# Reordered setup loads, a shorter last batch and another split of work in the last node stage of a graph network kernel

**Trace summary.** The page is one execution under the profiler, slowest core; times in us unless marked ns, Lnnn a source line. Parts: engine busy times, 40 slices in busy tenths (PEclk is TensorE's granted clock), DMA queues, the critical chain, the costliest instruction groups (busy, mean ns, idle before and its releaser), DMA issues. The chain is left out here.

```text
span 11637.0 us, 171809 instructions
## 1 busy us (share of the span) xinstructions
PE 6675.9 (57%) x33618; PEld 5236.3 (45%) x33619; DVE 5207.9 (45%) x18753; ACT 1847.8 (16%) x7478; POOL 8063.0 (69%) x8346
## 2 busy tenths in 40 slices
PE   3455555578877775555555444444446565655656
PEld 3455555455555555555555444444433232223533
DVE  4433333377777762222223322222243333336979
ACT  2111111111111111111111000000010000001223
POOL 4777777677777767777775677777767777773055
PEclk7555555577777775555555666666655656565578
DMA  2111111100000010000000111111123333336920
GB/s 74 33 33 33 33 33 33 31 7 7 7 7 7 7 11 13 13 13 13 13 13 14 27 26 26 26 26 26 26 65 104 104 104 104 105 105 196 327 73 14
DMA packets 566275, 560.96 MB, mean 48 GB/s; under 512 B 254309, under 2 KB 332969, under 8 KB 566208
## 3 DMA queue, kind: packets, MB, share of 16 engines
q1 hardware_dynamic: 295258, 379.97, 9.8%
q0 software_dynamic: 264416, 174.74, 9.6%
q10 hardware_dynamic: 6534, 5.48, 0.2%
HBM read 332.32 MB, written 227.19 MB: 48 GB/s over the span
## 5 line engine op out<-in xcount | busy, mean ns | idle before, releaser
L925 POOL DMA_INDIRECT p4msg<-table,p4idx x1568 | 1507.0, 961 | 615.4 <-issue 477.5
L925 POOL DMA_INDIRECT p2msg<-table16b,p2idx x1568 | 1502.7, 958 | 514.1 <-issue 477.6
L925 POOL DMA_INDIRECT p3msg<-table,p3idx x1568 | 1492.7, 952 | 525.7 <-issue 477.5
L925 POOL DMA_INDIRECT p1msg<-table,p1idx x1568 | 1495.3, 954 | 505.2 <-issue 477.4
L1647 POOL DMA_INDIRECT e_msg<-table_q,e_idx x1568 | 1494.1, 953 | 488.8 <-issue 477.5
L1036 PE MATMUL p1acc<-p1msg,p1hot 128*128 x4736 | 1047.4, 389 | 953.6 <-ACT p1msg L947 798.0
L1036 PE MATMUL p3acc<-p3msg,p3hot 128*128 x4736 | 1050.3, 402 | 945.2 <-ACT p3msg L947 945.2
L1036 PE MATMUL p4acc<-p4msg,p4hot 128*128 x4736 | 940.0, 386 | 1071.9 <-ACT p4msg L950 1071.2
L1036 PEld LDWEIGHTS p1acc<-p1msg,p1hot 128*128 128x128 f32 x4736 | 1024.8, 331 | 976.8 <-issue 976.8
L1036 PEld LDWEIGHTS p3acc<-p3msg,p3hot 128*128 128x128 f32 x4736 | 1024.9, 331 | 971.1 <-issue 971.1
L1036 PEld LDWEIGHTS p4acc<-p4msg,p4hot 128*128 128x128 f32 x4736 | 895.2, 294 | 1116.8 <-issue 1116.8
(11 more groups left out here) (472 smaller groups left out, 10376.9 us busy)
## 6 DMA issues: line engine op xcount, KB each, us to landing
node_at_edge<-p1zeros SPq DMA_DIRECT2D x196, 256.0 KB
at_edge<-node_at_edge SPq DMA_DIRECT2D x196, 256.0 KB
messages<-hid SPq DMA_DIRECT2D x196, 256.0 KB, 2.3
segment_matrices<-e_seg SPq DMA_DIRECT2D x196, 256.0 KB, 2.2
f_hid<-messages SPq DMA_DIRECT2D x196, 256.0 KB
f_seg<-segment_matrices SPq DMA_DIRECT2D x196, 256.0 KB, 3.9
prefix<-f_sum SPq DMA_DIRECT2D x196, 256.0 KB, 3.9
p1msg<-table,p1idx POOLq DMA_INDIRECT x1568
```

The source lines that it names most:

```text
L925: nc.gpsimd.indirect_dma_start(msg[:, k, u, 0:gathered], None, table, bass.IndirectOffsetOnAxis(idx[:, k, u:u + 1], 0)).then_inc(gathered_ ...
```

**Timings so far.**

| what | us |
|---|---|
| time, median of 3 runs | 11640.62 |
| the profiled execution's own time | 11638.99 |
| its span | 11637.0 |
| GpSimd busy | 8063.0 (69%) |
| TensorE busy (matmul) | 6675.9 (57%) |
| VectorE busy | 5207.9 (45%) |
| ScalarE busy | 1847.8 (16%) |
| from 11200 to the end (437 us, nearly all of `n5`): VectorE busy | 409.87 |
| the same stretch: TensorE, GpSimd, ScalarE busy | 301.25, 273.08, 178.79 |
| from 0 to 105 us (the setup block): VectorE, ScalarE busy | 34.57, 5.02 |

**Reference program.**

```python
edge_index = jnp.stack([src, dst])
# L0: three GCN convolutions, self loops added, deg = segment_sum(edge_weight, dst) + 1
out = segment_sum(norm[:, None] * h[row], col, n)          # widths 16, 32, 64
x = _layernorm(x + concat([x, x4]) @ lw + lb)
# L1: per-node std dev of the gathered rows
x = _layernorm(x + std_dev(x[src] grouped by dst))
# L2: per edge: h = [x_i, x_j - x_i] @ W.T + b, batch norm over all edges, leaky, mean by dst
x = _layernorm(x + summed / max(counts, 1))
# L3 (its last layer only counts): T = einsum('ne,reo->rno', x, weights[2]), 2 x 9 relations
m0, m1 = T[rel, src] + b[rel], T[rel + 9, dst] + b[rel + 9]
hidden = segment_sum(concat([m0, m1]), concat([src, dst])) / max(cnt, 1)
x = _layernorm(x + hidden)
```

**Patch.**

- Setup: each edge array is loaded in five parts instead of three. The one-per-batch neighbour indices (`prev_i`, `next_i`) go from SyncE's queue to the head of ScalarE's, and VectorE converts dst without waiting for them. The load of `X` goes from the head of ScalarE's queue to its end, with a semaphore of its own, and ScalarE no longer waits for the weights.
- Second block: VectorE's window step is split into two parts of four and three blocks.
- Passes: the last batch gathers 3 of its 8 tiles; the last four batches stand outside the loop. The `e_` pass gets the same, with its last step outside the loop.
- `n3`: ScalarE takes the layer norm's root ahead of the relu in each step.
- `n5`: relations lie in PSUM as 8, 8 and 2 in three banks instead of 6, 6 and 6. VectorE multiplies 8 by counts, ScalarE 10.

```diff
 PAD_NODE = NPAD - 1
+LAST_TILES = -(-(N_EDGES - (NQ - 1) * EB) // P)
 SLOTS = 4
...
-            return [(lambda t: t[:, 0, :], a[0:QH * EB].rearrange("(q e) -> q e", e=EB)),
-                    (lambda t: t[0:full, 1, :], a[QH * EB:(QH + full) * EB].rearrange("(q e) -> q e", e=EB)),
-                    (lambda t: t[full:full + 1, 1, 0:rest], a[(QH + full) * EB:N_EDGES].rearrange("(q e) -> q e", q=1))]
+            cuts = (0, 96, QH), (0, 96, full)
+            parts = []
+            for h in range(HALVES):
+                for q0, q1 in zip(cuts[h], cuts[h][1:]):
+                    parts.append((lambda t, h=h, q0=q0, q1=q1: t[q0:q1, h, :],
+                                  a[(h * QH + q0) * EB:(h * QH + q1) * EB].rearrange("(q e) -> q e", e=EB)))
+            parts.append((lambda t: t[full:full + 1, 1, 0:rest], a[(QH + full) * EB:N_EDGES].rearrange("(q e) -> q e", q=1)))
+            return parts
+        EDGE_PARTS = 5
         CONSTANTS = 17
...
                     sp.dma_start(part(dst_i), a).then_inc(s_dst, 16)
-                sp.wait_ge(s_pad, 4)
-                last = ins["dst"][0:(2 * QH - 1) * EB].rearrange("(q e) -> q e", e=EB)
-                with nc.allow_non_contiguous_dma(reason="one index per batch"):
-                    sp.dma_start(prev_i[1:QH, 0:1], last[0:QH - 1, EB - 1:EB]).then_inc(s_dst, 16)
-                    sp.dma_start(prev_i[0:QH, 1:2], last[QH - 1:2 * QH - 1, EB - 1:EB]).then_inc(s_dst, 16)
-                    sp.dma_start(next_i[0:QH, 0:1], last[1:QH + 1, 0:1]).then_inc(s_dst, 16)
-                    sp.dma_start(next_i[0:QH - 2, 1:2], last[QH + 1:2 * QH - 1, 0:1]).then_inc(s_dst, 16)
-                    sp.dma_start(next_i[QH - 2:QH - 1, 1:2], ins["dst"][(2 * QH - 1) * EB:(2 * QH - 1) * EB + 1][None, :]).then_inc(s_dst, 16)
                 sp.wait_ge(s_pad, 5)
...
-                act.wait_ge(s_dst, 16 * 8)
-                act.wait_ge(s_pad, 2)
-                act.dma_start(X[:, 0:NB - 1, :], ins["x"][0:(NB - 1) * P, :].rearrange("(h l) d -> l h d", l=P)).then_inc(s_rest, 16)
-                act.dma_start(X[0:N_NODES - (NB - 1) * P, NB - 1, :], ins["x"][(NB - 1) * P:N_NODES, :]).then_inc(s_rest, 16)
+                act.wait_ge(s_pad, 4)
+                last = ins["dst"][0:(2 * QH - 1) * EB].rearrange("(q e) -> q e", e=EB)
+                with nc.allow_non_contiguous_dma(reason="one index per batch"):
+                    act.dma_start(prev_i[1:QH, 0:1], last[0:QH - 1, EB - 1:EB]).then_inc(s_near, 16)
+                    act.dma_start(prev_i[0:QH, 1:2], last[QH - 1:2 * QH - 1, EB - 1:EB]).then_inc(s_near, 16)
+                    act.dma_start(next_i[0:QH, 0:1], last[1:QH + 1, 0:1]).then_inc(s_near, 16)
+                    act.dma_start(next_i[0:QH - 2, 1:2], last[QH + 1:2 * QH - 1, 0:1]).then_inc(s_near, 16)
+                    act.dma_start(next_i[QH - 2:QH - 1, 1:2], ins["dst"][(2 * QH - 1) * EB:(2 * QH - 1) * EB + 1][None, :]).then_inc(s_near, 16)
                 act.wait_ge(s_pad, 7)
...
                     act.dma_start(a, b).then_inc(s_wts, 16)
-                act.wait_ge(s_rest, 16 * 8)
-                act.wait_ge(s_wts, 16 * len(loads(w2_raw)))
+                act.dma_start(X[:, 0:NB - 1, :], ins["x"][0:(NB - 1) * P, :].rearrange("(h l) d -> l h d", l=P)).then_inc(s_x, 16)
+                act.dma_start(X[0:N_NODES - (NB - 1) * P, NB - 1, :], ins["x"][(NB - 1) * P:N_NODES, :]).then_inc(s_x, 16)
+                act.wait_ge(s_rest, 16 * 2 * EDGE_PARTS)
                 nc.scalar.copy(src_f[:], src_i[:])
...
                 link(V.memset(far[0:1, 0:1], -1.0))
-                dve.wait_ge(s_dst, 16 * 8)
-                link(V.tensor_copy(next_f[:], next_i[:]))
-                link(V.tensor_copy(prev_f[:], prev_i[:]))
+                dve.wait_ge(s_dst, 16 * EDGE_PARTS)
                 V.tensor_copy(dst_f[:], dst_i[:]).then_inc(s_dstwin, 1)
...
                 link(TT(same[:, :, 1:EB], dst_f[:, :, 1:EB], dst_f[:, :, 0:EB - 1], ALU.is_equal))
-                dve.wait_ge(s_ew, 48)
+                dve.wait_ge(s_ew, 16 * EDGE_PARTS)
                 link(V.tensor_tensor_scan(running_w[:].rearrange("q h e -> q (h e)"), same[:].rearrange("q h e -> q (h e)"),
                                           ew_f[:].rearrange("q h e -> q (h e)"), 0.0, ALU.mult, ALU.add))
+                dve.wait_ge(s_near, 16 * 5)
+                link(V.tensor_copy(next_f[:], next_i[:]))
+                link(V.tensor_copy(prev_f[:], prev_i[:]))
                 link(TT(link_q[:], dst_f[:, :, 0], prev_f[:], ALU.is_equal))
...
+                act.wait_ge(s_x, 32)
                 def step(g, i, k, first):
...
                     dve.wait_ge(w_got[k], (i + 1) * (16 * GROUP))
-                    nodes = node_f[:, bass.ds(g * GROUP, GROUP)][:, :, None].to_broadcast([P, GROUP, P])
-                    TT(cmp[:], window[:, k, :, 0:P], nodes, ALU.is_equal).then_inc(w_chain, 1)
-                    dve.wait_ge(w_chain, g * 3 + 1)
-                    TT(window[:, k, :, P:2 * P], cmp[:], window[:, k, :, P:2 * P], ALU.mult).then_inc(w_chain, 1)
-                    TT(window[:, k, :, 0:P], window[:, k, :, 0:P], nodes, ALU.is_le).then_inc(w_chain, 1)
-                    dve.wait_ge(w_chain, g * 3 + 3)
-                    V.reduce_sum(upto[:, bass.ds(g * GROUP, GROUP)], window[:, k, :, 0:P], AX.X)
-                    V.reduce_sum(deg[:, bass.ds(g * GROUP, GROUP)], window[:, k, :, P:2 * P], AX.X).then_inc(w_taken, 1)
+                    parts = (0, 4), (4, GROUP)
+                    for a, z in parts:
+                        nodes = node_f[:, bass.ds(g * GROUP + a, z - a)][:, :, None].to_broadcast([P, z - a, P])
+                        TT(cmp[:, a:z, :], window[:, k, a:z, 0:P], nodes, ALU.is_equal).then_inc(w_chain, 1)
+                    for n, (a, z) in enumerate(parts):
+                        nodes = node_f[:, bass.ds(g * GROUP + a, z - a)][:, :, None].to_broadcast([P, z - a, P])
+                        dve.wait_ge(w_chain, g * 6 + n + 1)
+                        TT(window[:, k, a:z, P:2 * P], cmp[:, a:z, :], window[:, k, a:z, P:2 * P], ALU.mult).then_inc(w_chain, 1)
+                        TT(window[:, k, a:z, 0:P], window[:, k, a:z, 0:P], nodes, ALU.is_le).then_inc(w_chain, 1)
+                    for n, (a, z) in enumerate(parts):
+                        dve.wait_ge(w_chain, g * 6 + 2 * n + 4)
+                        V.reduce_sum(upto[:, bass.ds(g * GROUP + a, z - a)], window[:, k, a:z, 0:P], AX.X)
+                        last = V.reduce_sum(deg[:, bass.ds(g * GROUP + a, z - a)], window[:, k, a:z, P:2 * P], AX.X)
+                    last.then_inc(w_taken, 1)
                     dve.wait_ge(w_taken, g + 1)
...
+        def over_batches_but_last(engine, work):
+            skewed(engine, [(0, work)], first_at=SLOTS, total=NQ - SLOTS, unrolled=SLOTS)
+            for n in range(NQ - SLOTS, NQ):
+                work(n, n // SLOTS, n % SLOTS, False)
+        def tiles_gathered(n):
+            return LAST_TILES if isinstance(n, int) and n == NQ - 1 else QT
         def block_pass(tag, table, gathered, sums, weighted=False, types=None, squares=False, learn=False,
...
                             settled(pool)
-                            for u in range(QT):
+                            for u in range(tiles_gathered(n)):
                                 nc.gpsimd.indirect_dma_start(
                                     msg[:, k, u, 0:gathered], None, table,
                                     bass.IndirectOffsetOnAxis(idx[:, k, u:u + 1], 0)).then_inc(gathered_rows[k], 16)
-                        skewed(pool, [(0, gather)], first_at=SLOTS, total=NQ, unrolled=SLOTS)
+                        over_batches_but_last(pool, gather)
...
                                 nc.scalar.copy(msg[:, k, :, gathered:gathered + R], type_hot[:, bass.ds(n * QT, QT), :])
-                            act.wait_ge(gathered_rows[k], (i + 1) * (16 * QT))
+                            act.wait_ge(gathered_rows[k], i * (16 * QT) + 16 * tiles_gathered(n))
                             if weighted:
...
                         layernorm_root(act, var, rooted, g, v[:], rv[:])
-                    skewed(act, [(0, take_turned), (1, relu), (3, root_of)])
+                    skewed(act, [(0, take_turned), (3, root_of), (1, relu)])
...
                 def _(pool):
-                    def step(i, first):
+                    def step(i, first, final=False):
                         for k in range(SLOTS):
                             pool.wait_ge(idx_ready, i * SLOTS + k + 1)
                             if not first:
                                 pool.wait_ge(hid_ready, (i - 1) * SLOTS + k + 1)
                             settled(pool)
-                            for u in range(QT):
+                            for u in range(LAST_TILES if final and k == SLOTS - 1 else QT):
                                 nc.gpsimd.indirect_dma_start(msg[:, k, u, :], None, table_q,
```

(27 more changed lines are left out.)

**Predicted.** The prediction took GpSimd's row gathers to bound the five edge passes and VectorE the last node stage; 32 (passes) + 20 (setup) + 22 (last node stage) = 74 us gave 11,567 us, range 11,535 to 11,602.

**Outcome.** The edit saved 1.3% of the run time.

The changed kernel takes 11481.11 us (median of four runs, 11480.23 to 11489.69) against 11637.03 us: a ratio of 0.9867, 95% interval 0.9850 to 0.9884. It is faster by 156 us, twice what was forecast and outside the range.

A forecast was written before the change was run, and what follows sets the result against it.

The forecast's parts named there:

- The setup's 20 us: Setup: issuing X last and freeing the dst copy from neighbour indices starts both chains earlier; 20 us won, not 30.
- The split of VectorE's window step: Second block: splitting VectorE's window operations wins nothing, because the block is held by gathers; zero us.
- ScalarE's layer norm root ahead of the relu: Third node stage: the reordered root on ScalarE wins nothing; counted as zero us.
- The last node stage: 22 us: Last node stage, taken as VectorE's: a shorter product, less something for ScalarE coming late; 22 us won.
- The product term: Last node stage: four relations fewer in VectorE's product of 12 save about 0.27 us per block, 26 us over 98.
- The term of about 4 us taken off for a late ScalarE: Last node stage: ScalarE, with four more activations, comes late to GpSimd's halving; 26 us counted as 22.
- The rival named in the forecast: Last node stage: ScalarE with ten activations becomes the limit, 98 us lost, ending at 11,687 us; slower was given 0.02.
- The passes over the edges: 32 us: Five edge passes: five of the last batch's eight gathers dropped, at 1.27 us each, about 6.3 us per pass; 32 us.
- The step from gathers that end 6.3 us sooner to a pass that ends 6.3 us sooner: Each edge pass: nothing follows the dropped gathers on GpSimd, so the last batch is ready about 6.3 us sooner.

**Why the prediction missed.**

The direction was right, the size was not: 74 us forecast, 156 us measured. By the two traces the setup gained 38.5 us more than its term, the last node stage 11.5 us more, and two parts that had been counted as zero gained 26.2 and 9.7 us. The main cause of the result is in the setup, and it is a part of the change that the forecast passed over: **the cut of the edge arrays at 96 rows**. Before, each of four arrays was loaded as 98, 97 and 1 rows, and while the first 97-row transfer ran the DMA engines stood at a share of 0.06, one of sixteen, at 26 GB/s, with one 4 KB packet after another in one queue. With that cut alone put into the kernel before, the next block started at 49.5 us instead of 105.5 and the kernel took 11590.2 us instead of 11643.6. With the cut alone taken out of the changed kernel, it started at 98.6 us instead of 47.0 and the kernel took 11541.8 us, a gain of 101.8 us over the kernel before timed beside it instead of 155.9. With only the 97 rows cut, it started at 48.6 us.

- The setup's 20 us, to be won by issuing the load of X last because it holds ScalarE's queue, failed as a mechanism. X ahead of the other loads was priced by the 30.81 us for which its issue blocked the queue, and the order was seen as the cost. With the old order and the cut, that same issue took 14.83 us and X at the head cost little: the new order is worth 2.5 us with the cut and 6.9 us without it. The setup gained 58.5 us; the cut alone gives 56.0 when it is put in, and costs 51.6 when it is taken out. The trace of before had the sign: 26 GB/s and a share of 0.06 while engines waited for data.
- The split of VectorE's window step, counted as zero because gathers hold that block, failed as a step. The gathers do set the pace there, but 28 of the 98 took over 1.05 us, most of them because VectorE's operations with two inputs hold them (up to 1.83 us instead of 0.95), and half-sized operations hold them for less (mostly up to 1.37 us). What all 98 took above 0.945 us each fell from 26.2 to 16.5 us, which is the 9.7 us that this block gained. With the step whole again, the window gathers spread over 170.0 us instead of 160.3.
- ScalarE's layer norm root ahead of the relu in the third node stage was counted as zero without a reason, and that failed. VectorE waited 30.1 us in 14 groups for a root of 0.2 us, which stood on ScalarE behind a relu that waited for TensorE; with the root first it waits 3.8 us. With that order alone undone the wait is 30.2 us again, and a group takes 7.32 us instead of 5.65. The stage gained 26.2 us.
- The last node stage: 22 us forecast, 33.5 measured (30.4 by the slowest of the four other traces with the new split). The product term was exact (946 to 681 ns, 26.0 us over 98). The term of about 4 us taken off for a late ScalarE had the wrong sign. ScalarE's last activation of a block ends after VectorE's product in 46 of 98 blocks, in 5 before, and GpSimd's halving of 1.4 us starts 0.85 us behind the product in the median, 0.08 before. So it falls beside other operations of VectorE and holds those instead. Three of them became 39.6 us shorter (24.3 to 8.8, 21.0 to 8.8, 20.5 to 8.6), others gained back about 27 us (the squares +4.8, the variance scaling +9.7, the writes of X +8.1, small ones more), VectorE's idle time grew by 5.7 us. With the old split alone put back, all these durations returned to within a few ns, and 33.4 us were lost. Whether the halving moves for the later ScalarE or for the shorter product no run separates, as the split was put back whole.
- The rival named in the forecast, ScalarE as the new limit of that stage, didn't occur: it is busy 256 of 400 us, though VectorE's idle time grew.
- The passes over the edges: 32 us forecast for five gathers fewer in each of five, 30.8 us measured between the two traces. That close a match is in part luck: over all traces the passes took 9954.7 and 9962.2 us with the old code and 9923.8 to 9942.4 us with the new, a gain of 12 to 38 us. No run put the eight gathers back alone.
- The step from gathers that end 6.3 us sooner to a pass that ends 6.3 us sooner failed in `p2`, where nothing was won (+3.8 us): its tail is TensorE's. After the last gathers TensorE is busy nearly without a gap, 17.50 of 18 us before at a granted clock of 1.00, and 26.71 of 27 us after at 0.75:

```profile
4215.00:4242.00 27.00, 26.71 (x147) 19.55 (x147) 15.04 (x65) 1.70 (x8) 0.05 (x1) 0.75 0.01 1
```

For the first part of that stretch its clock was at the lower of its two levels, 1.2 GHz (12 key matmuls in 4.58 us), before it rose to 2.4 GHz in the course of unbroken work (12 in 2.43 us). The clock, and not only the code, sets this tail's length. From the last gather to the last addition the same new code took 23.0 us at a mean granted clock of 0.93, 27.8 us at 0.75 and 34.4 us at 0.61; the old code took 18.4 us at 0.98 and 22.7 us at 0.77. Why the clock rose at another moment in each trace stays open: TensorE had waited 5.19 and 2.27 us for messages ahead of the tail in the changed kernel, and 6.00 and 2.78 us in the kernel before, where the clock was up when the tail began.

In `p3` and `p4` more was won than the gathers explain (7.7 and 11.8 us against 6.3). Passes of equal code differ by some us from execution to execution: first to last gather of `p4` took 1972.9 to 1979.0 us in the six traces with the new passes. So single passes aren't explained here, only that their sum fell.

**What to carry to other kernels.**

Where engines wait for loads, read the DMA share and the GB/s of that stretch before judging the order of the queues: a share near 1/16 points at the shape of a transfer, and cutting it so that most rows form a multiple of 16 is a small cure (97 rows into 96 and 1). A queue's long issue time can be the sign of a slow transfer ahead, not the cost of the one that it names. On an engine that runs in order, put the short operation that another engine waits for ahead of one that itself waits; and where VectorE and GpSimd both work on SBUF, a change of pace can move time between operations that the diff doesn't touch. And where the same code differs by 18 us between traces, as the five passes do here, a term of 30 us that comes out to 1 us is not yet confirmed to 1 us.

**What was not expected of the hardware.**

- One transfer of 97 rows runs on one DMA engine of sixteen at 26 GB/s, its 4 KB packets one after another; one of 98 rows has about 14 packets at a time and does nearly as well as one of 96 (the next block starts 1.6 us apart).
- What is issued behind such a transfer waits too: in the changed kernel with three parts put back, issues took 28.46 us (edge weights), 33.90 us (edge types) and 17.59 us (a store), against 1.61 and 1.63 us for the first two with the cut.
- Holding between VectorE and GpSimd works both ways: 0.62 us become 1.82 behind a GpSimd operation of 1.40 us, and a gather of 0.95 us becomes 1.83 beside a VectorE operation of 1.08 us with two inputs. With the new split the last stage gained 4.4 to 7.5 us more than the shorter products alone explain (30.4 to 33.5 against 26.0).
